# An embedding lookup and ranking kernel: subtractions cut into 512-element pieces, and filling matmuls taken out of the tail

**Profile.** One profiled execution on the slowest core, in us unless ns is written; L12 is line 12 of the kernel. 1 busy time (PEld: TensorE's weight loads), 2 busy tenths in 40 slices (PEclk: granted clock), 3 DMA queues, 4 the chain that ended last, 5 costly groups with the idle time before them and its releaser, 6 DMA issues.

```text
span 110.8 us, 3700 instructions
## 1 busy us (share of the span) xinstructions
PE 99.8 (90%) x1562; PEld 88.7 (80%) x1562; DVE 75.6 (68%) x187; ACT 54.4 (49%) x153; POOL 71.5 (64%) x75
## 2 busy tenths in 40 slices
PE   4969999999999849999999999979881799999993
PEld 4936887888889749989888898979671799999991
DVE  2799999999999999347475872213587068470832
ACT  4163637456737940203975854310691578271721
POOL 2778778777787777777677777777677776000000
PEclk9999999999999999999999999999999769999999
DMA  1995876827837228821212212121112211100000
GB/s 21 271 269 132 240 225 207 238 73 210 228 90 197 59 47 333 315 71 53 56 53 73 64 48 59 53 70 49 53 53 69 68 47 56 36 0 6 0 0 0
DMA packets 4872, 11.62 MB, mean 105 GB/s; under 512 B 2100, under 2 KB 2236, under 8 KB 4728
## 3 DMA queue, kind: packets, MB, share of 16 engines
q1 hardware_dynamic: 2680, 6.93, 20.9%
q0 software_dynamic: 2176, 4.46, 14.5%
HBM read 11.24 MB, written 0.00 MB: 101 GB/s over the span
## 4 chain that ended last, share of the span: by engine, by line
PE 53%; DVE 26%; POOL 9%; issue 6%; DMA 4%; POOLq 1%; DVEq 0%
DVE onehot L739 15%; PE acc L492 12%; PE acc L582 9%; POOL rows L429 9%; DVE low L749 7%; PE acc L449 6%; PE wide L537 6%; PE acc L627 5%; PE wide L556 5%; PE wide L572 3%; PE tp L505 3%; DMA rows<-in_tbl_dram,idx 2%; PE tp L582 2%; DMA ids_int<-in_ids_picked_dram 2%; DVE pairs L810 2%
## 5 line engine op out<-in xcount | busy, mean ns | idle before, releaser
L429 POOL DMA_INDIRECT rows<-in_tbl_dram,idx x68 | 70.7, 1040 | 21.6 <-issue 19.8
L739 DVE TENSOR_SCALAR onehot<-wanted,rownum 125x1024 fp32r<-125x1024 f32 x40 | 27.0, 742 | 0.0
L449 PE MATMUL acc<-onehot,high 125*128 125x512 f32 x48 | 18.2, 399 | 1.3 <-ACT high L872 0.9
L492 PE MATMUL acc<-onehot,high 125*128 125x256 f32 x64 | 17.0, 300 | 1.4 <-DVE low L749 1.4
L449 PE MATMUL acc<-onehot,low 125*128 125x512 f32 x48 | 17.3, 392 | 0.0
L872 ACT CAST high<-table 125x1024 fp32r<-125x1024 f32 x10 | 10.5, 1050 | 11.0 <-DMA table<-in_tbl_dram 7.9
L492 PE MATMUL acc<-onehot,low 125*128 125x256 f32 x64 | 15.8, 283 | 0.0
L281 DVE COPY pairs<-wide 26x64 f32<-26x64 f32 (+2 forms) x52 | 11.0, 211 | 5.8 <-PE wide L537 5.2
L582 PE MATMUL acc<-pairs,w_sb 128*128 128x128 f32 x112 | 14.0, 278 | 0.0
L492 PEld LDWEIGHTS acc<-onehot,high 125*128 125x128 f32 x64 | 12.1, 190 | 2.2 <-issue 1.6
L505 PE MATMUL tp<-ident,rows 128*128 128x128 f32 x64 | 10.1, 278 | 3.8 <-DMA rows<-in_tbl_dram,idx 3.2
(11 more groups left out here) (60 smaller groups left out, 108.8 us busy)
## 6 DMA issues: line engine op xcount, KB each, us to landing
table<-in_tbl_dram SPq DMA_DIRECT2D x10, 448.0 KB
rows<-in_tbl_dram,idx POOLq DMA_INDIRECT x68, 2.8
w_sb<-in_w_dram SPq DMA_DIRECT2D x1, 1024.0 KB, 4.8
table<-in_tbl_dram SPq DMA_DIRECT2D x10, 52.0 KB
w_sb<-in_w_dram SPq DMA_DIRECT2D x1, 512.0 KB, 6.7
pairs<-in_dense_dram SPq DMA_DIRECT2D x4, 8.0 KB
pairs<-stage SPq DMA_DIRECT2D x4, 8.0 KB
pairs<-stage SPq DMA_DIRECT2D x4, 10.5 KB
```

The costliest lines, as they stand in the source:

```text
L429: pool.indirect_dma_start(row(c, t), None, gathered[t - K], bass.IndirectOffsetOnAxis(ap=idx[:, c, t - K:t - K + 1].bitcast(U32), axis=0), ...
L449: return nc.tensor.matmul(acc[:, pick_bank(p, t), :], part[:, p % 2, t, k, :], onehot[:, (HOT[p] + k) % HOTBUFS, t, :], start=start, stop= ...
L492: last = nc.tensor.matmul(acc[:, pick_bank(p, t), cols], part[:, p % 2, t, k, :], onehot[:, (HOT[p] + k) % HOTBUFS, t, cols], start=(k == ...
L739: nc.vector.tensor_scalar(onehot[:, n % HOTBUFS, 0:WIDTH[p], :], wanted[:, p % 2, 0:WIDTH[p], :], rownum[:, k:k + 1], None, ALU.is_equal). ...
```

**Starting point.**

| what | before |
|---|---|
| time, median of 3 runs | 112.87 us (112.73 to 112.88) |
| the profiled execution's own time, and its span | 112.63 us, 110.8 us |
| TensorE busy / VectorE / ScalarE / GpSimd | 90% / 68% / 49% / 64% |
| 68 indirect DMAs on GpSimd | 70.7 us busy, mean 1040 ns, 21.6 us idle before them |
| 40 one-hots on VectorE, 125x1024 | 27.0 us, mean 742 ns |
| 10 subtractions on VectorE, 125x1024 | 11.7 us, mean 1209 ns |
| granted TensorE clock, 84.0 to 86.6 us | 1.00 |
| the same, 86.6 to 88.0, 88.0 to 90.0, 90.0 to 92.0 us | 0.71, 0.50, 0.85 |
| early_gram, 128 matmuls, in the chain of waits | 86.60 to 92.08 us |
| late_gram, 128 matmuls, in the chain of waits | 98.51 us, for 3.84 us |

**Computes.**

```python
e = jnp.stack([tbl_0[ids[:, 0]], ..., tbl_26[ids[:, 26]]], axis=1)   # 512 x 27 x 128
interactions = jnp.einsum('bnd,bmd->bnm', e, e)
i, j = jnp.triu_indices(27, k=1)
z = interactions[:, i, j]                                            # 512 x 351
h = jnp.concatenate([z, dense_ctx], axis=1)
h = jnp.maximum(h @ W_top1 + b_top1, 0.0)                            # 512 wide
h = jnp.maximum(h @ W_top2 + b_top2, 0.0)                            # 256 wide
y = h @ W_top3
```

**Modification.** Each subtraction of 1024 elements a partition becomes two of 512, one after the other, and the semaphore is raised after the second. The function `keep_busy`, and its call between the transposes of groups 16 and 17 (four matmuls of the identity into a free bank), are gone.

```diff
+LOW_PIECE = 4
...
-            def keep_busy(c, times):
-
-                o = h1_order(c)[0]
-                bank_free(c, o)
-                for _ in range(times):
-                    nc.tensor.matmul(h1_bank(c, o), ident[:, :], ident[:, :], start=True, stop=True)
...
             transposes(16)
-            keep_busy(2, 4)
             transposes(17)
...
-                nc.vector.tensor_tensor(low[:, p % 2, t, 0:k, :], table[:, i % TABLEBUFS, 0:k, :],
-                                        high[:, p % 2, t, 0:k, :].bitcast(F32), ALU.subtract).then_inc(s_low, 1)
+                for a in range(0, k, LOW_PIECE):
+                    last = nc.vector.tensor_tensor(low[:, p % 2, t, a:a + LOW_PIECE, :],
+                                                   table[:, i % TABLEBUFS, a:a + LOW_PIECE, :],
+                                                   high[:, p % 2, t, a:a + LOW_PIECE, :].bitcast(F32), ALU.subtract)
+                last.then_inc(s_low, 1)
```

More of the change, by code:

```diff
@@ L93, in dlrm_tower @@
     assert D == P and B == CHUNKS * P == BANK and F <= QUAD - DROWS and OB1 == 4 and OB2 == 2
-    assert min(PER_ROW) == MOST and max(WIDTH) <= PAIR and HOT[NSETS] - HOT[WHOLE] <= HOTBUFS and HALVED == 2
+    assert min(PER_ROW) == MOST and MOST % LOW_PIECE == 0 and max(WIDTH) <= PAIR and HOT[NSETS] - HOT[WHOLE] <= HOTBUFS and HALVED == 2
     assert all(picked[i].shape[0] == PR * PER_ROW[SET_OF[i]] <= EXACT_ROWS for i in range(K))
```

**Estimate beforehand.** From about 69 us on, GpSimd's stream of 68 gathers was taken to set the end. 112.87 - 1.7 us, with a small share for the clock, gave 111.0 us, range 110.2 to 112.2.

**Effect.** The kernel now needs 2.3% less time.

| | before | changed |
|---|---|---|
| time, median of 4 executions | 112.88 us (112.73 to 112.93) | 110.28 us (110.23 to 112.94) |
| ratio | | 0.977, 95% interval 0.9753 to 0.9787 |
| mean duration of a gather, last gather starts | 1040 ns, 92.89 us | 971 ns, 88.39 us |
| group 17 transposed, early_gram begins | 85.44, 86.60 us | 84.69, 86.93 us (the profiled execution) |

By these medians the kernel is 2.6 us faster. Executions of one and the same kernel differ by where TensorE's clock falls to 0.50. The profiled execution of the changed kernel is the slowest of the four (112.94 us, span 111.1 us), with the clock down in two places; three others took 110.23 to 110.31 us, and had mean clocks of 1.00 and 0.984. Two further executions took 112.99 and 110.26 us.

What follows compares the result with a forecast made beforehand.

Steps and rivals of the forecast that it cites:

- The forecast of 1.9 us: Whole kernel: 112.87 us less 1.7 us and a small share for the clock, giving 111.0 us.
- That GpSimd's stream set the tail of the kernel before, and that whatever lengthens one gather delays all later ones: From about 69 us, GpSimd's 68 gathers set the end; pauses between gathers never exceed 0.30 us; TensorE waits 2.37 us.
- That a gather needs a boundary between two VectorE instructions: Gathers beside VectorE: each needs such a boundary at its start; four pay about 1 us each, a fifth half that.
- 1.8 us saved on GpSimd: Gathers beside VectorE's picking: boundaries about 0.6 us apart, not 1.13; the 26th starts near 44.9 instead of 46.7 us.
- that GpSimd still sets the tail afterwards: After the change, gathered rows still decide when group 17 comes; TensorE's delay from 40 us fits in its slack.
- all behind group 17 comes earlier by what the gathers save: Group 17's rows and everything behind them come about 1.7 us earlier.
- the 0.6 that I put first: VectorE's picking grows by 10 x 0.06 = 0.6 us, perhaps 1.3, delaying TensorE from 40 us on.
- a small share: Clock in early_gram (5.48 us, mostly at 0.71 and 0.50): the drop may vanish or stay; small part of the sum.
- capped at 0.8 us: If early_gram's clock drop vanishes, the last rows cap the further gain at about 0.8 us.
- That the filling is off the path: Before group 17, the filling matmuls on TensorE (1 us) do not lie on the path.
- slack before the gathered rows: TensorE has some 3 us of slack before group 17.

Runs made afterwards that it cites:

- all three with late gathers: Changed kernel with 10, 14 or 22 memsets of 128x224 on GpSimd ahead of the 36th gather: medians of 4 111.83, 113.96 and 116.14 us.
- ten memsets: Changed kernel plus ten memsets of 128x224 on GpSimd ahead of the 36th gather: median of 4 111.83 us, fastest 110.67 us.

**Why the prediction was right, and where its size was off.**

**The cause.** A gather that starts while VectorE works on one long instruction waits for the end of it. With each subtraction in one instruction of 1024 elements, four gathers took 1.97 us and one 1.49 instead of about 1; with two of 512 none does, and the last of the 68 gathers starts 4.5 us earlier (88.39 against 92.89 us). That is the main cause of the gain, and both sides of it were tried. With the subtractions split and the filling matmuls kept, ten executions had a median of 111.44 us beside 112.87 for the kernel before, two of them at 110.10 and 110.34; so the removal of the filling isn't needed for the gain. With the filling taken out alone the kernel took 113.94 us, no gain. With the split in place, but the gathers held up by extra work on GpSimd until they were as late as before, it took 113.96 us, and the gain was gone. The gain comes in two parts: TensorE reaches early_gram about 0.9 us earlier (an estimated 85.7 us against 86.60), and the pause of 2.37 us for gathered rows before it is broken up. After that pause the clock fell to 0.50, which cost 1.5 us (24.2 instead of 22.7 us to the end). Why the fall is rarer without the pause is not shown: in the profiles early_gram then follows a wait of 1.73 us, and after that same wait the clock fell in three of them and stayed at 1.00 in another (with pieces of 128 and 896 elements).

**How far the number was luck.** Four executions gave 2.6 us. Over 11 executions of the changed kernel and 33 of the kernel before, the averages are 111.9 and 113.4 us, 1.5 us apart, and single executions of the changed kernel took 110.23 to 116.04 us. The forecast of 1.9 us lies between the two, but the measured 110.28 us is near the low end of the forecast range (110.2 us), and it hangs on where the clock fell in those four.

**That GpSimd's stream set the tail of the kernel before, and that whatever lengthens one gather delays all later ones.** Right. Once memsets on GpSimd had made the gathers as late as before (last start 93.28 us), a delay of 2.5 us more (95.82) raised the time from 113.96 to 116.14 us.

**That a gather needs a boundary between two VectorE instructions.** Right: with pieces of 128 and 896 elements, one gather fell into a long piece and took 1.57 us, 0.63 us more than 0.94, about what was left of that piece. The Trainium skill, SBUF — State Buffer, section "SBUF: two separate sides", has a mechanism (SBUF is the memory in which the engines find their tiles): VectorE and GpSimd share a pair of ports, and where a subtraction with two inputs in SBUF meets a GpSimd operation that reads SBUF, the one that starts first gets the pair "for the whole instruction; the other fully blocks". On GpSimd's side the trace agrees, in the gathers' 1.97, 1.57 and 0.94 us; which port they wait for, no run here shows. The same page, section "Who interferes with whom", says that a subtraction with both inputs in SBUF blocks only what GpSimd reads, not what it writes. No run here tells reads from writes; that such a subtraction holds up an indirect gather the 1.97 us do show.

**Mis-sized: 1.8 us saved on GpSimd.** It was 4.5. I had stepped the gathers through the boundaries, with an estimated piece of 0.597 us where it took 0.61. By that estimate the first pair, which begins at 8.91 us, has boundaries at 10.70 (8.91 + 3 x 0.597) and 11.30 us, and a gather ready at 10.76 us just misses the first. In the run that gather started at 10.78 us, with a boundary near 10.80 (8.97 + 3 x 0.61), and was done in 0.95 us. From there my gathers arrived at the start of each pair and lost 0.5 us in it, the real ones (14.68, 16.00, 17.27, 18.52) hit every boundary. Counted by the rows of the kernel before (a gather ends 0.90 us after the boundary, and 0.30 us pass before the next), it would have been ready at 10.71 us (9.51 + 1.20) and still have missed 10.70 by 0.01. So a few hundredths of a us decided over a wait in each of five pairs, and such stepping could only have said "between no wait and half a wait for each pair", about 2 to 4.5 us.

**Failed: that GpSimd still sets the tail afterwards, and that all behind group 17 comes earlier by what the gathers save.** The gathers came too early for TensorE and ScalarE to follow. The last gather of group 17 starts at 78.40 instead of 82.90 us, but TensorE transposes the group at 84.69, and early_gram then waits 1.73 us for ScalarE, which copies group 17 only after six other copies. Holding up the gathers by 3.4 us again cost 0.4 us (110.67 against 110.31 us at a clock of 1.00). Of the 4.5 us, about 0.9 arrive at the start of early_gram (an estimate, for the executions of about 110.3 us, of which there is no profile). A part of the rest went to VectorE: its pairs grew by 0.17 us each (2.44 against 2.27 us), 0.9 us in five, more than the 0.6 that I put first, and TensorE, which waits for the last low parts near 41 us, goes on at 41.70 instead of 40.59 us.

**Mis-sized: the clock.** I gave it "a small share", capped at 0.8 us since the last rows would then end last; they don't (the last gather starts at 88.39 us, early_gram is still running then). It is the larger half: 1.5 us of span, where an execution of the changed kernel is free of it in the tail. It is not certain in each execution. Of 11 of the changed kernel, five took 110.23 to 110.31 us, and others up to 116.04, with the clock low near 42 us as well. What the traces show beside it: before, TensorE was idle for 2.37 and 0.62 us with one short group between; with the filling out and the rows late, for 3.12 to 3.33 us, and then none of 12 executions had a mean clock above 0.97; in the profiles of the changed kernel, for 0.29 to 0.41 and 1.73 us. The two errors, too much given to early_gram's start and too little to the clock, went against each other: the sum said 1.9 us, 2.6 were measured.

**That the filling is off the path.** Right for the changed kernel as far as seen: with the filling put back alone, its fastest executions took 110.10 and 110.34 us against 110.23 to 110.31, and early_gram began at 87.00 us against 86.93. The reason I gave, slack before the gathered rows, was wrong: ScalarE's copies end last. In a kernel with whole subtractions the filling seems to be worth about 1 us (113.94 us without it beside 112.87 with it; ratio 1.0127, 0.9997 to 1.0256).

**What to carry to other kernels.**

Where GpSimd issues gathers beside VectorE, look at the durations of single gathers, not their mean: two clear levels (here 0.94 and 1.97 us) can mean that they wait for VectorE's instruction, and then the longest instruction counts, not the work in it; cutting it cost some 0.09 us of VectorE for each cut here. Before a saving in a stream is carried to the end, ask how far the next engine can follow: here 4.5 us of gathers were worth 0.9 us of start, and the second part came from the pause that they closed, through the clock. Filling matmuls are a remedy for a pause: here, taking them out seemed to cost 1 us beside the pause of 2.37 us, and nothing once it was gone. And where the times of one kernel spread over several us, as 110.23 to 116.04 us here, four executions do not fix the size of a gain.

**What was not expected.**

- The kernel with pieces of 128 and 896 elements reached 108.55 us at a clock of 1.00, 1.7 us under the best of the changed kernel, although its gathers end 0.6 us later. In its profile early_gram begins at 86.33 us against 87.00 with even pieces, at the same places of low clock. Why was not followed.
- In the profiles of all kernels with pieces and free gathers, VectorE and ScalarE stand still for 2.5 to 2.8 us near 60 to 63 us, and the chain of waits of the changed kernel runs through it:

```profile
60.34 2.63 another core or an unknown queue
```

  TensorE's first layer starts behind it, at 66.07 instead of 62.61 us. In the kernel before, with the filling alone taken out, and in all three with late gathers the wait isn't there, and with ten memsets the layer starts at 64.76 us at the same low clock near 42 us; so it costs about 1.3 us and goes with the gathers' timing. What is waited for stays open: by the program these copies wait only for a group of pair multiplications, whose last is over at 61.42 us in the trace (60.56 + 0.86), and they start at 62.99. It may be a part of why so little of the 4.5 us arrives; no run tests it.
- The low clock near 42 to 46 us, after a pause of 1.3 us for VectorE: 256-column matmuls took 0.41 us in steps of 0.21, instead of 0.28 us in steps of 0.12. The profile of the kernel with the split alone has this low clock and no other, and took 111.49 us; that fits the changed kernel's 111.44 against 110.31 us, so it seems to cost about 1.1 us. But two executions of the changed kernel had a mean clock of 0.984 as well and took 110.23 and 110.31 us; where their clock fell no profile shows. The pause does not explain it alone, since the kernel before, after 1.42 us, kept the full clock.
